# Three moves in a delta-rule decoder layer: router products, the order of output products, magnitude sums

## What was changed

Three moves; no computation is added or taken out.

1. In step -1 the router products and the bias products, which stood between the first two turns and `proj(1)`, now stand behind `proj(1)` and turns 2 and 3. ACT's copies of turns 2 and 3 move ahead of `turn_block`, `tap0(1)`, `tanh(0)` and the copy of `M`.
2. In `output` the five products take part 0 of `onT` first (rows 0 and 1 of it) and part 1 (row 2) last. Output 0 waits for part 0 before its first product and for part 1 before its fifth. Before, it waited for both before its first.
3. The two products of the magnitude sums move from the first turn of step 24 to the end of that step, between the two state products. DVE's `magnitudes` moves from the middle of step 24 to the start of step 25, and PE's wait for it from the first turn of step 24 to the first turn of step 25.

```diff
@@ -792,11 +792,7 @@
                 if i == 0:
                     past(pe, "silu_done", 3 * m + 3)
                 past(pe, "tok_read", B * m + i)
-                if i == 0 and st.n == TERN - 1:
-                    past(pe, "fsum_ready", 1)
-                    for e, at in enumerate((C_U, C_GT)):
-                        last = nc.tensor.matmul(bank[2][:, 3 * P + 8:3 * P + 8 + N_W], cst[:, at:at + P], fall[:, :], start=(e == 0), stop=(e == 1))
-                    last.then_inc(s["fgam_done"], 1)
+                if i == 0 and st.n == TERN:
                     past(pe, "fsum_ready", 2)
                 for t in range(3):
                     src = qT[(st.c + 1) % CH][:, i, :] if t == 0 else yv[st.pm][:, t - 1, i, :]
@@ -931,16 +927,18 @@
 
                 n = st.n
                 if i == 0:
-                    past(pe, "onT_ready", 2 * n)
+                    past(pe, "onT_ready", 2 * n - 1)
                     past(pe, "wo_ready", 2 * st.k + 2 if st.c else 2 * st.k)
                 if i < 2 and st.recur:
                     past(pe, "qs_read", B * n + 2 * i + 2)
                 if i < 2 and not st.recur:
                     past(pe, "gate_ready", 2 * n - 1 + i)
                 wh, wl = wo[st.wn]
-                terms = [(onT[:, 0, i, :], wh[:, 0, :]), (onT[:, 0, i, :], wl[:, 0, :]), (onT[:, 2, i, :], wh[:, 0, :]),
-                         (onT[:, 1, i, :], wh[:, 1, :]), (onT[:, 1, i, :], wl[:, 1, :])]
+                terms = [(onT[:, 0, i, :], wh[:, 0, :]), (onT[:, 0, i, :], wl[:, 0, :]), (onT[:, 1, i, :], wh[:, 1, :]),
+                         (onT[:, 1, i, :], wl[:, 1, :]), (onT[:, 2, i, :], wh[:, 0, :])]
                 for e, (o, w) in enumerate(terms):
+                    if i == 0 and e == 4:
+                        past(pe, "onT_ready", 2 * n)
                     last = nc.tensor.matmul(bank[(4, 7, 6, 5)[i]][:, :], o, w, start=(e == 0), stop=(e == len(terms) - 1))
                 last.then_inc(s["wo_done"], 1)
 
@@ -974,6 +972,9 @@
                 if not st.recur:
                     turn(0)
                     turn(1)
+                    proj(1)
+                    turn(2)
+                    turn(3)
                     if n == -1:
                         pe.wait_ge(s["set_in"], 96)
                         for d in range(KC):
@@ -984,10 +985,6 @@
                         for e in range(KC):
                             last = nc.tensor.matmul(bank[4][:, KC * NSET:(KC + 1) * NSET], bqb[:, e, :], RT[:, e, :], start=(e == 0), stop=(e == KC - 1))
                         last.then_inc(s["set_done"], 1)
-                    proj(1)
-                    turn(2)
-                    turn(3)
-                    if n == -1:
                         g_all = sc[:, G_, :, :].rearrange("p n b -> p (n b)")
                         nc.tensor.matmul(bank[3][:, 0:NS * B], U, g_all, start=True, stop=True)
                         nc.tensor.matmul(bank[3][:, NS * B:], ones[:, :], g_all, start=True, stop=True).then_inc(s["cums_done"], 1)
@@ -1077,6 +1074,11 @@
                 pair_of(st, "su_done", 0, 4, lambda i: K2[:, i, :], lambda i: Dl[:, i, :], rows=DK, product=c < CH - 1)
                 if st.turn:
                     past(pe, "tok_read", B * n + 2 * B)
+                if n == TERN - 1:
+                    past(pe, "fsum_ready", 1)
+                    for e, at in enumerate((C_U, C_GT)):
+                        last = nc.tensor.matmul(bank[2][:, 3 * P + 8:3 * P + 8 + N_W], cst[:, at:at + P], fall[:, :], start=(e == 0), stop=(e == 1))
+                    last.then_inc(s["fgam_done"], 1)
                 pair_of(st, "su_done", 1, 2, lambda i: K2[:, i, :], lambda i: Dl[:, i, :], rows=DK, product=c < CH - 1)
 
             all_steps(step)
@@ -1265,15 +1267,13 @@
                     return
                 if n == -1:
                     tap0(st, 0)
-                    tokens(st, 0)
-                    tokens(st, 1)
+                    for i in range(B):
+                        tokens(st, i)
                     turn_block()
                     tap0(st, 1)
                     tanh(st, 0)
                     a.wait_ge(s["set_done"], 1)
                     nc.scalar.activation(M[:, :, :].rearrange("p k n -> p (k n)"), bank[4][:, 0:KC * NSET], ACT.Copy, scale=float(D) ** -0.5).then_inc(s["set_read"], 1)
-                    tokens(st, 2)
-                    tokens(st, 3)
                     tanh(st, 1)
                     tap0(st, 2)
                     a.wait_ge(s["cums_done"], 1)
@@ -1517,6 +1517,8 @@
                 def rec(i):
                     return T_, lambda: recursion(i)
 
+                if n == TERN:
+                    magnitudes()
                 if n == TERN - 1:
                     v.wait_ge(s["fw_done"], N_J)
                     nc.vector.tensor_reduce(fall[:, :], fsum[:, :, :], AXX, ALU.add).then_inc(s["fsum_ready"], 1)
@@ -1573,7 +1575,7 @@
                 if n == 1:
                     v.wait_ge(s["const_ready"], 18)
                 for go, what in ((T_, keyscale), (T_, masked), (R_ and n > 0, y16), (P_, lambda: conv(st, 0, 1)), (P_, lambda: conv(st, 0, 2)), (R_, products), (P_, lambda: conv(st, 0, 3)),
-                                 (R_, lambda: w_pair(0)), (R_, lambda: w_pair(1)), (n == 0, set_mask), (n == TERN - 1, magnitudes), (True, lambda: lows(0)), (O_, gated), rec(0), rec(1),
+                                 (R_, lambda: w_pair(0)), (R_, lambda: w_pair(1)), (n == 0, set_mask), (True, lambda: lows(0)), (O_, gated), rec(0), rec(1),
                                  rec(2), rec(3), (P_, lambda: silu(st, 0)), (O_, low), (P_, lambda: conv(st, 1, 1)), (P_, lambda: conv(st, 1, 2)), rec(4),
                                  (P_, lambda: conv(st, 1, 3)), rec(5), rec(6), (True, lambda: lows(1)), (P_, lambda: silu(st, 1)), rec(7),
                                  (O_, lambda: add_x(0)), rec(8), (O_, lambda: add_x(1)), rec(9), (P_, lambda: conv(st, 2, 1)), rec(10),
```

## The computation

```python
# 1. gated delta rule: 16 heads, keys of 96, values of 192
q, k, v = silu(causal_conv4(h @ Wq)), silu(causal_conv4(h @ Wk)), silu(causal_conv4(h @ Wv))   # then q, k to unit length
beta, g = 2 * sigmoid(h @ Wb), -exp(A_log) * softplus(h @ Wa + dt_bias)
S = S * exp(g_t);  delta = (v_t - k_t S) * beta_t;  S = S + k_t delta;  o_t = q_t S            # token by token
x = x + (rmsnorm(o) * norm_weight * silu(h @ Wg)) @ Wo
# 2. every token picks two of four allowed sets
scores = ((h @ W_q.T + b_q) @ desc_router.T) / sqrt(512);  x = x + softmax(top2(scores)) @ ctx
# 3. feed-forward with weights rounded to -1, 0, 1 (times their mean magnitude) and 8-bit activations
x = x + bitlinear(silu(bitlinear(h, gate_w)) * bitlinear(h, val_w), out_w)
```

## Baseline

| | |
|---|---|
| median of the runs, us | 2435.1 (2432.44 to 2437.48) |
| profiled execution, us | 2445.16, its span 2443.3 |
| busy share of the span | PE 95%, weight loads 68%, DVE 87%, ACT 58%, POOL 44% |
| mean granted clock of PE | 0.973 of 2.4 GHz |
| DMA | 120.76 MB, 49 GB/s, q1 18.5% of the 16 engines' time |
| chain that ended last | only the last stage, 9% of the span on PE, is followed by the profile |

### One profiled run, no edit

The page is one execution under the profiler, slowest core; times in us unless marked ns, Lnnn a source line. Parts: engine busy times, 40 slices in busy tenths (PEclk is TensorE's granted clock), DMA queues, the critical chain, the costliest instruction groups (busy, mean ns, idle before and its releaser), DMA issues. The chain is left out here.

```text
span 2443.3 us, 55402 instructions
## 1 busy us (share of the span) xinstructions
PE 2331.3 (95%) x19896; PEld 1650.2 (68%) x19896; DVE 2117.5 (87%) x4579; ACT 1429.3 (58%) x3891; POOL 1068.5 (44%) x1543
## 2 busy tenths in 40 slices
PE   5899999999999999999999999999999999778999
PEld 3677767777776767676767676777777776663554
DVE  8899999999998989999989999999898989548786
ACT  5466666666565656666666666665555555332665
POOL 3534354444434354535334544444443435214564
PEclk8899999999999999999989999999999999788999
DMA  5211122222221112222212222221111111030000
GB/s 138 58 35 50 47 54 52 54 52 54 52 54 37 51 45 63 60 63 61 56 35 57 63 60 63 61 63 37 37 34 33 21 33 22 16 122 13 22 23 27
DMA packets 289390, 120.76 MB, mean 49 GB/s; under 512 B 211510, under 2 KB 267094, under 8 KB 288604
## 3 DMA queue, kind: packets, MB, share of 16 engines
q1 hardware_dynamic: 289116, 117.21, 18.5%
HBM read 85.42 MB, written 31.74 MB: 48 GB/s over the span
## 5 line engine op out<-in xcount | busy, mean ns | idle before, releaser
L1322 DVE SCALAR_TENSOR_TENSOR d_y<-bank,d_cw,d_y 128x508 f32<-128x508 f32 (+2 forms) x576 | 422.3, 733 | 10.9 <-ACT d_y L1091 5.4
L710 POOL TENSOR_TENSOR d_V<-d_tok,d_kinv 128x640 f32<-128x640 f32 (+1 forms) x128 | 131.8, 1050 | 347.9 <-issue 335.5
L726 POOL TENSOR_SCALAR d_ms<-d_sso 128x4 f32<-128x4 f32 x64 | 14.6, 228 | 565.9 <-ACT d_junk L1229 565.9
L1500 DVE SCALAR_TENSOR_TENSOR x<-bank,x 128x512 f32<-128x512 f32 x256 | 173.4, 677 | 46.0 <-PE bank L944 45.9
L1091 ACT ACTIVATE d_y<-bank,d_cw 128x512 f32<-128x512 f32 x192 | 131.3, 684 | 93.1 <-PE bank L783 90.7
L1214 ACT ACTIVATE d_thg<-bank 128x384 f32<-128x384 f32 x128 | 62.3, 487 | 209.8 <-PE bank L901 209.8
L1486 DVE SCALAR_TENSOR_TENSOR d_on<-d_O,d_rn,d_gate 128x192 f32<-128x192 f32 x256 | 160.8, 687 | 1.5 <-POOL d_rn L731 1.5
L748 POOL TENSOR_SCALAR d_K<-d_tok,d_Em 128x96 f32<-128x96 f32 x256 | 148.4, 596 | 0.0
L1140 ACT ACTIVATE d_tok<-bank 128x384 f32<-128x384 f32 x256 | 125.7, 491 | 34.9 <-PE bank L803 31.0
L1098 ACT ACTIVATE d_th<-d_y 128x512 f32<-128x512 f32 x192 | 121.7, 634 | 38.0 <-DVE d_y L1328 29.6
L675 POOL TENSOR_TENSOR d_Gm<-cst,gh 128x512 f16<-128x512 f32 x128 | 141.3, 1124 | 0.1
(11 more groups left out here) (313 smaller groups left out, 7145.9 us busy)
## 6 DMA issues: line engine op xcount, KB each, us to landing
lt_blocks<-d_LT SPq DMA_DIRECT2D x64, 256.0 KB, 2.8
d_fw<-turned_gate_w SPq DMA_DIRECT2D x32, 256.0 KB, 3.1
d_XT<-x_blocks SPq DMA_DIRECT2D x128, 64.0 KB, 2.4
d_X<-x_blocks SPq DMA_DIRECT2D x128, 64.0 KB, 2.4
d_fw<-turned_val_w SPq DMA_DIRECT2D x32, 256.0 KB, 3.1
d_fw<-turned_out_w SPq DMA_DIRECT2D x32, 256.0 KB, 2.9
d_st<-in_L_attn_Wg_dram SPq DMA_DIRECT2D x16, 384.0 KB, 4.1
ternary<-d_ft SPq DMA_DIRECT2D x48, 128.0 KB, 2.1
```

The lines of the kernel that those rows point to most:

```text
L710: last = nc.gpsimd.tensor_tensor(V[q][:, :, lo:hi], tok[q][:, :, at:at + hi - lo], over(kinv[:, :], 2, hi - lo), ALU.mult)
L1322: nc.vector.scalar_tensor_tensor(out=yy[:, :, tap:], in0=pp[:, :, 0:P - tap], scalar=cw[:, ds(st.kp, 1), t, 3 - tap], in1=yy[:, :, tap:], ...
L1500: nc.vector.scalar_tensor_tensor(out=xs, in0=bank[(4, 7, 6, 5)[i]][:, :], scalar=1.0 / (SO * SW), in1=xs, op0=ALU.mult, op1=ALU.add).then_ ...
```

## Forecast, written ahead of the run

The prediction took a tight pair of PE (busy 95%) and DVE (87%) to bound the chunk steps. Its terms, 4.5 + 0.5 + 1.2 + 0.6 = 6.8 us, bring 2435.1 to 2428.3, with a range from 2424 to 2435.

## Timing with the edit

The edit hardly moved the run time (-0.32%).

The changed kernel takes 2426.9 us, the median of 16 runs (2423.2 to 2434.6), against 2434.9 for the kernel before in 16 runs: a ratio of 0.9968, with a 95% interval from 0.9958 to 0.9979, or 7.8 us of gain (5.1 to 10.2). Measured a second time, beside other experiments, the ratio was 0.9975 (0.9965 to 0.9984), or 6.1 us. The prediction was 2428.3, a gain of 6.8.

What follows compares the result with a forecast made beforehand.

Steps and rivals of the forecast that it cites:

- The clock rises with the projection and holds: Step -1: full clock comes in or right behind proj(1), so the 40 router instructions cost 0.105 us each, 4.2 in all.
- Its two rivals: Step -1: the clock rises with time (2431.0 us, chance 0.17), or does not hold (2436.1 us, chance 0.14).
- The opening, 4.5: Step -1: the reordered router products and proj(1) bring the first solve of step 0 earlier, worth 4.5 us.
- So PE's wait for `set_read` is hidden by the running sums: Step -1: ACT's copy of M is over near the router's end, its wait covered by running sums of 0.9 us.
- DVE's 4.01 and `turn_block`: Step -1: DVE's 4.01 us wait for tap0(1) goes, with turn_block at 72.47 and the convolution 4.0 us earlier.
- Outputs in mid-run, 0.5: First steps of heads 1 to 15: most of the 0.48 us gain is waited again at add_x(2); 0.5 us in all.
- The three last outputs, 1.2: Last three output waits, 2106.05 to 2166.99: each gains 0.48 us; 1.2 taken in all (0.5 to 1.7).
- The magnitude sums, 0.6: Step 24: DVE's two operations and most of its wait for high leave, some given back; net 0.6 us (0 to 1.5).
- The mid-run rival: Mid-run: one more half-clock stretch costs 6.65 us, giving 2434.9, or 2441.6 with two; chance 0.10.
- the prediction's last rival: Whole kernel: only the opening's 4.5 us is gained, outputs and sums go into DVE and DMA waits; 2430.6, chance 0.09.

Runs made afterwards that it cites:

- doubled router: The 32 router products made twice, in the kernel before and in the changed kernel; first solve of step 0 came 6.5 and 2.6 us later, no total time given.
- opening alone: The kernel before with only the step -1 reordering of the router products and ACT's copies; ratio 0.9978 (0.9967 to 0.9988), 5.4 us.
- moved copy: The changed kernel with ACT's copy of M in step -1 ahead of tanh(0); ratio 0.9956 (0.9939 to 0.9972) to the kernel before, 2428.1 us.
- outputs alone: The kernel before with only the new order of the output products; ratio 0.9991 (0.9980 to 1.0001), 2.2 us, not told from none.
- sums alone: The kernel before with only the magnitude sums moved; ratio 0.9988 (0.9977 to 0.9999), 2.9 us.
- the kernel with the earlier `add_x`: The changed kernel with the third add_x of a head's first step two places earlier in DVE's queue; ratio 0.9994 (0.9981 to 1.0006) to the kernel before.

## Looking back

### Why the prediction was right, and where a step missed

- *The clock rises with the projection and holds.* Shown by both kernels with the doubled router. Its two rivals each fall by a run of their own. The sentence of the Trainium skill quoted beside the rival (TensorE: Matmul & The Clock Gate, section "What's actually happening"), by which the activity of the engine releases the throttle, does not carry over to the router products here: 15.3 us of them without a gap left the clock at 0.50.
- *The opening, 4.5.* The kept part is read at the second solve of step 0: from the first turn of step -1 that solve stands 31.68 us away in the kernel before (62.29 to 93.97), 27.39 in the profile after (61.78 to 89.17) and 27.09 in the second profile of the same kernel (61.59 to 88.68), so 4.3 and 4.6; the opening alone gives 4.5 (61.59 to 88.77), and its timed gain is 5.4. The two kernels with the old opening and another part have 31.68 and 31.77, as before. The number is right; three steps on the way to it are not. `proj(1)` was priced wholly at half clock, to end at 69.22, 5.11 after its start; the clock rose inside it, and it took 3.71 (63.60 to 67.31).
- *"So PE's wait for `set_read` is hidden by the running sums"* is the step that failed. The copy was to be over near the router's end, and the running sums were to cover the rest. Counted from the first turn, PE was through the router at 11.40 us (73.18) and not at 12.81 (75.1), mostly because of the faster projection, and ACT's copy ended at 13.34 (75.12), later than the prediction's steps give, as `turn_block` ahead of it in ACT's queue was 0.56 late. So PE waited 0.92. The cover was sized with PE's time at its slowest. The error did not show in the sum: `proj(2)` ended 16.93 us behind the first turn (78.71), where the prediction has 17.16 (79.45), and the moved copy showed that the wait costs nothing 6 us later.
- *DVE's 4.01 and `turn_block`.* The wait of DVE is gone: `conv(1, 1)` starts at 74.03 with no idle time ahead of it. But it comes 3.5 earlier and not 4.0, counted from the first turn, because the DVE chain ahead of `turn_block` grew by the 0.55 that POOL's `values` cost it. The prediction took that chain as unchanged, and asked only whether ACT's copies could hold `turn_block` up.
- *Outputs in mid-run, 0.5.* Nothing that can be seen: the median distance from a head's first solve to the next is 30.35 in the kernel before, 30.33 after and in its second profile, and 30.26 with the outputs alone. That rules out 0.48 a head; 0.5 in all is too small to be told from zero this way. The waits moved as the text says, 0.43 to 0.93.
- *The three last outputs, 1.2.* With the opening alone the three waits are 1.67, 1.37 and 1.18; with the change 1.18, 0.89 and 0.69: 0.49 each against the 0.48 of the prediction. I expected the first at 0.9 because in the profile before it was 1.38. What of it reaches the end can't be told apart: from the solve of step 61 to the end the two profiles after have 386.91 and 390.49 us and the outputs alone 391.25, and the three without the part (before, opening alone, sums alone) 391.75, 389.82 and 389.86.
- *The magnitude sums, 0.6.* The `gam` wait is gone, as predicted, but with the outputs changed too the pair of step 24 waits 1.16 for `add_x`,

```profile
870.95 0.89 PE L909 MATMUL bank<-d_V,d_XT 128*128 128x192 f32 x4 [1.16 <-DVE x L1500]
```

  and from the solve of that step to the next it takes 31.61 (31.65 in the second profile) against 31.58 before: nothing is left. With the sums alone the same wait is 0.68 and the distance 30.99, so 0.6 as in the sum. The term was sized as if the parts added; the output's 0.5 and the sums' 0.6 end in the same wait. The 2.9 us timed for the sums alone (0.2 to 5.6) is more than anything that its trace shows at step 24, though 0.6 lies within the interval; whether there is more stays open.
- *The mid-run rival.* Half-clock stretches came and went in both kernels; none can be put down to the change.

So of the 6.8, 4.3 to 4.6 are found in the opening, up to 1.5 at the last outputs, and nothing between; that is 4.3 to 6.1, and the two comparisons say 6.1 and 7.8 with intervals that reach down to 3.9 and 5.1. This is nearer to the prediction's last rival, by which the opening's 4.5 is all there is, than to its sum: the second comparison can't rule that rival out, and the first puts the gain only 0.6 above it at the least. The opening's mechanism was right; that the whole came so near to 6.8 is in part luck, as the 1.1 of the outputs in mid-run and the sums was not found.

### What to carry to other kernels

Where equal work runs at two clock levels, find in the trace behind which work the level rises, and put the long stretch of products after it; the router's 40 products went from 8.4 us to 4.4 without an instruction saved. A wait of PE that was taken away here in steps in which DVE has no idle time appeared again at the next result of DVE, so read the next bracket on PE's timeline before giving the gain a number, and don't add two parts that end in the same bracket. And work moved from DVE to an idle POOL isn't free, nor is POOL work that a reordering lets start earlier: price what DVE does at the same time.

### What the runs showed of the hardware

Operations of DVE and POOL that overlap held each other up: 32x8 elements took 1.43 us in place of 0.15 and ended with POOL's subtraction; 32x512 took 1.75 in place of 1.06 behind one that was running; and a POOL subtraction 2.07 in place of 1.16 where DVE was first. One row doesn't fit: in the kernel with the earlier `add_x` the 32x8 addition took 0.15 at 223.09, 0.02 us behind the start of POOL's `values`. Both DVE rows are operations on two operands from SBUF; POOL's own spans are rough in the profile, so the DVE rows carry the reading. The Trainium skill (GPSIMD Engine Reference, section "8. Key points") says that POOL shares its SBUF interfaces with VectorE, with contention for DVE instructions that have two SBUF inputs; these rows agree, and show that the one who comes second can wait for about the whole rest of the other.
